# A four-layer graph kernel: the first layer's prologue rewritten

**Profile.** The page is one execution under the profiler, slowest core; times in us unless marked ns, Lnnn a source line. Parts: engine busy times, 40 slices in busy tenths (PEclk is TensorE's granted clock), DMA queues, the critical chain, the costliest instruction groups (busy, mean ns, idle before and its releaser), DMA issues. The chain is left out here.

```text
span 485.1 us, 7605 instructions; the slowest of 8 cores (475.4 to 485.1 us)
## 1 busy us (share of the span) xinstructions
PE 399.0 (82%) x2908; PEld 197.8 (41%) x2908; DVE 319.5 (66%) x556; ACT 308.7 (64%) x472; POOL 199.1 (41%) x148
## 2 busy tenths in 40 slices
PE   1576687999989588999999999998998787688794
PEld 0465223333334234344445353544433344355453
DVE  3158757999994549766666676767631855684583
ACT  3274627888883439766666666767653654885781
POOL 1699209899995016433333333333320331000000
PEclk9988797999999669999999999999999998888788
DMA  3950000000000000000000000000000000000000
GB/s 68 307 103 1 1 2 0 0 1 1 0 0 3 0 0 1 1 1 2 0 1 2 1 1 2 0 1 1 1 2 0 2 1 0 1 0 2 3 1 22
DMA packets 9444, 6.55 MB, mean 14 GB/s; under 512 B 7232, under 2 KB 8384, under 8 KB 9408
## 3 DMA queue, kind: packets, MB, share of 16 engines
q1 hardware_dynamic: 9408, 6.07, 5.1%
HBM read 5.81 MB, written 0.26 MB: 13 GB/s over the span
## 5 line engine op out<-in xcount | busy, mean ns | idle before, releaser
L614 POOL TENSOR_SCALAR l_prob<-l_prob,l_rowinv 128x1024 f32<-128x1024 f32 x72 | 80.6, 1119 | 150.7 <-DVE l_rowinv L610 150.6
L597 DVE CUSTOM_DVE_ANT_0 l_prob<-l_ps_score,mask 128x1024 f32<-128x1024 f32 x72 | 87.9, 1223 | 57.7 <-PE l_ps_score L775 57.5
L604 ACT ACTIVATE l_prob<-l_prob,l_negmax 128x1024 f32<-128x1024 f32 x72 | 82.9, 1152 | 20.9 <-DVE l_negmax L597 20.8
L150 POOL TENSOR_TENSOR l_r<-l_r,l_ex 128x1024 f32<-128x1024 f32 x32 | 75.7, 2388 | 23.1 <-ACT l_ex L547 22.9
L775 PE MATMUL l_ps_score<-xt,y 64*128 64x512 f32 x256 | 72.0, 636 | 1.4 <-DVE y L907 0.9
L636 ACT ACTIVATE l_pt<-l_ps_turn 128x512 f32<-128x512 f32 x72 | 43.0, 598 | 47.1 <-PE l_ps_turn L624 46.5
L624 PEld LDWEIGHTS l_ps_turn<-ident,l_prob 64*128 64x128 f32 x1152 | 46.6, 138 | 57.2 <-issue 43.9
L624 PE MATMUL l_ps_turn<-ident,l_prob 64*128 64x64 f32 x1152 | 49.0, 224 | 13.5 <-DVE l_pt L643 8.9
L651 PE MATMUL l_ps_z<-l_pt,hx 128*64 128x512 f32 x224 | 55.5, 605 | 0.0
L643 DVE COPY l_pt<-l_ps_turn 128x512 f32<-128x512 f32 x72 | 48.7, 676 | 8.8 <-PE l_ps_turn L624 8.7
L541 ACT ACTIVATE l_r<-l_zc,l_nagg 128x1024 f32<-128x1024 f32 x32 | 36.7, 1148 | 15.7 <-DVE l_zc L422 15.7
(11 more groups left out here) (297 smaller groups left out, 604.3 us busy)
## 6 DMA issues: line engine op xcount, KB each, us to landing
pairs<-in_adj_dram SPq DMA_DIRECT2D x4, 1024.0 KB, 11.8
l_ww<-in_L_gnn_Wh_dram SPq DMA_DIRECT2D x2, 256.0 KB, 13.1
x<-in_x_dram SPq DMA_DIRECT2D x1, 256.0 KB, 3.1
l_r<-in_L_gnn_H_dram SPq DMA_DIRECT2D x1, 256.0 KB, 7.9
l_wo<-in_L_gnn_W_out_dram SPq DMA_DIRECT2D x1, 256.0 KB, 13.2
out_dram<-x SPq DMA_DIRECT2D x1, 256.0 KB, 2.6
l_w_in<-in_L_gnn_W_dram SPq DMA_DIRECT2D x4, 16.0 KB, 2.4
l_fcw<-in_L_gnn_fcW_dram SPq DMA_DIRECT2D x2, 32.0 KB, 9.2
```

Of the source, the lines that this page charges most:

```text
L150: nc.gpsimd.tensor_tensor(r[s % 4][:], r[s % 4][:], ex[s % 2][:], ALU.add).then_inc(S["t_done"], 1)
L597: self.nc.vector.tensor_tensor_reduce(out=self.prob[i % 4][:], in0=self.ps_score[i % 2][:], in1=mask, scale=-1.0, scalar=3.0e38, op0=ALU.a ...
L604: self.nc.scalar.activation(self.prob[i % 4][:], self.prob[i % 4][:], ACT.Exp, bias=self.negmax[:, c], scale=-1.0, accum_out=self.rowsum[: ...
L614: self.nc.gpsimd.tensor_scalar(self.prob[i % 4][:], self.prob[i % 4][:], self.rowinv[:, i % 4:i % 4 + 1], 1.0, ALU.mult, ALU.mult).then_in ...
```

**Timings so far.**

- median of 3 runs: 484.57 us (483.13 to 484.91)
- profiled execution: 486.83 us
- its span (slowest core, core 5; the eight: 475.4 to 485.1): 485.1 us
- busy, share of the span: TensorE / VectorE / ScalarE / GpSimd: 82% / 66% / 64% / 41%
- mean granted clock of TensorE, core 5: 0.934

**Computes.**

```python
h = maximum(layernorm(x), 0)                       # x: 8 x 1024 x 64; first of four layers
def L0(x, H, adj, W, W_ind, a_node, a_gn, a_ge, fcW, fcb, av):   # x here is h; N = 1024, E = F = 64
    h = x @ W
    s = leaky_relu(h @ a_node, 0.2)
    alpha = softmax(where(H.T > 0, s, NEG), -1)    # E x N
    agg = alpha @ h                                # E x F
    beta = sigmoid((h @ a_gn)[None, :] + (agg @ a_ge)[:, None])
    all_he = elu(beta[..., None] * h + (1 - beta[..., None]) * agg[:, None, :])
    industry = (adj / maximum(adj.sum(-1), 1)[:, None]) @ (x @ W_ind)
    se = tanh(elu(agg) @ fcW + fcb) @ av
    coefs1 = softmax(where(H > 0, se, NEG), -1)    # N x E
    g = einsum("ne,enf->nf", coefs1, all_he)
    coefs2 = softmax(tanh(stack(industry, g) @ fcW + fcb) @ av, over the two)
    return coefs2[0] * industry + coefs2[1] * g
x = x + L0(h, ...)      # then three attention layers that use adj as a mask
```

**Change tried.** Loads: W comes right behind x, twice for each half of the partitions in one DMA, then the two columns, H, W_ind, the first adjacency block; the small late weights stand behind the first block instead of the second. The norm writes its result twice, into `pair`, so that ScalarE's four doubling copies are gone. The mask of H moves from GpSimd into VectorE's norm, between the variance and the root. The leaky relu is ScalarE's Prelu instead of a copy and a maximum; the softmax over nodes is no longer normalized: a column of ones beside `h_n` brings the sums, and `agg` is divided. The attention masks move from GpSimd to VectorE, the last three behind the loop. `beta`, its high and low parts and the tanh go by halves. One tile `share` gives both `beta*c` and `(1-beta)*c` in one pass. The products of `industry` move into loop steps 3 to 10, one block a step; the row degrees go into the loop, one every third step; the inverse degrees are spread by 16 small products late in the loop. Fourteen filler products are put on TensorE ahead of real ones.

```diff
             sp.dma_start(x[:], x_in.rearrange("b (k p) f -> p (b k) f", p=P)).then_inc(S["x_in"], 16)
+            for rows in rows_of:
+                sp.dma_start(w_in[rows, 0:2, :], W.unsqueeze(1).broadcast_to([F, 2, F])).then_inc(S["w_in"], 16)
...
-            for to, sources, done in ((w_in, (W, W), "w_in"), (both_in, (W, W_ind), "both_in")):
-                for rows in (slice(0, F), slice(F, P)):
-                    for c, src in enumerate(sources):
-                        sp.dma_start(to[rows, c, :], src).then_inc(S[done], 16)
             sp.dma_start(h_rows[:], H.rearrange("(k p) e -> p k e", p=P)).then_inc(S["h_in"], 16)
+            for rows in rows_of:
+                sp.dma_start(w_in[rows, 2, :], W_ind).then_inc(S["ind_in"], 16)
             for i in range(TPH):
-                if i == 2:
+                if i == 1:
                     (loads of fcW, fcb, a_ge, av)
@@ GpSimd
-            nc.gpsimd.tensor_scalar(mask_rows[:], h_rows[:], 0.0, MASKED, ALU.is_le, ALU.mult)
-            (eight times) nc.gpsimd.tensor_scalar(mask[:, k, :], pairs[:, k, :], 0.0, MASKED, ALU.is_equal, ALU.mult)
@@ TensorE
+            keep_busy(ps_d[:, 0:P], 10)
             after("w_in", 4 * 16)
...
-            for m in range(NT):
-                last = each_half(ps_c[:, halves[1]], xw[:, m, 0:F], [adj_t[:, m, c] for c in halves],
-                                 start=(m == 0), stop=(m == NT - 1))
-            last.then_inc(S["ind_raw"], 1)
...
-            after("hlin", 2)
-            after("blo")
-            after("selectors", 2)
-            for s in range(-1, PAIRS + LAG + 1):
+            after("blo", 2)
+            after("selectors", 2)
+            b_in(0)
+            b_in(1)
+            after("c_n")
+            (transposes of c_n)
+            after("zc_done")
+            b_in(2)
...
+            for s in range(2, PAIRS + LAG + 1):
                 (c_in and b_in of the step)
+                if LAG <= s < LAG + NT:
+                    industry(s - LAG)
+                if s == PAIRS - LAG:
+                    (16 products that spread the inverse degrees)
@@ VectorE
+            norm.on_vector(dve, x, hx, pair, mask_members)
...
-            for c in range(2):
-                tt(c_n[:, :, c, :], lc[:], over_e(2), ALU.mult).then_inc(S["c_n"], 1)
+            tt(c_n, lc[:].unsqueeze(2).broadcast_to(twice),
+               lc_stat[:, 2, :].unsqueeze(2).unsqueeze(3).broadcast_to(twice), ALU.mult).then_inc(S["c_n"], 1)
...
-            tt(m1[:], ps_d[0:E, :], beta[0:E, :], ALU.mult).then_inc(S["m1"], 1)
-            tt(c1[:], ps_d[0:E, :], m1[:], ALU.subtract).then_inc(S["c1"], 1)
+            tt(split[:, c], ps_d[:, c], share[:, c], ALU.mult).then_inc(S["split"], 1)      (two halves)
@@ ScalarE
-            for k in range(2, TPH):
-                degree(k)
...
+            for s in range(1, PAIRS + 1):
                 (relu_step(s), exp_step(s - 1))
+                if s % 3 == 1 and 1 <= s <= 22:
+                    degree(s // 3)
@@ LayerNorm.on_vector
+        if meanwhile:
+            meanwhile()
         dve.wait_ge(self.rooted, 1)
...
+                for c in range(2):
+                    last = vector.scalar_tensor_tensor(out=doubled[:, part, c, :], in0=self.rows(hx, k), scalar=0.0,
+                                                       in1=self.over_features(self.rstd, part), op0=ALU.max,
+                                                       op1=ALU.mult)
```

More of the change, by code:

```diff
@@ L78, in layer0 @@
     selector = lambda s: flat(sel[:, s])
-    norm = LayerNorm(nc, ctx, "layer0", squares, eps, first=True)
[L81 to L85, removed]
+    by_rows = lambda t: t.rearrange("p (j m n) -> p m j n", j=2, n=F)
+    turned_into = (ps_a, ps_b, ps_a, ps_b, ps_c, ps_a, ps_c, ps_b)
+    w_st, both_st = flat(w_hl[:, 0:2]), flat(w_hl[:, 1:3])
+    sums, agg_ps, agg_turned, u_ps, se_ps = (ps_d[:, c] for c in (
+        slice(HALF, HALF + F + 1), slice(HALF, HALF + F), slice(0, E), slice(HALF + P, HALF + P + E), slice(P, P + E)))
+    norm = LayerNorm(nc, ctx, "layer0", squares, eps, first=True)
+    names = ("signs shared x_in w_in ind_in h_in late_in const spread hmask w_turned w_copied v_ready v_hi w_hi v_lo w_lo "
+             "hm_turned xt hh ll v lean peak alex al_turned al_out hn hn_out xw_out ht "
+             "ht_out hg agg agg_inv agg_d agg_back agg2 he_ex he_min he_done age_raw age selectors ut ut_out se tanh_b "
+             "beta bhi blo lc mx lcs lce lcsum lcinv c_n c_turned chi split clo bsum lin hlin masked "
+             "turned untied_act untied_dve ind_raw ind_out degrees floored inverted inv_row ind "
              "b_in zc_done r_done ex_done t_done c_in u_done folded "
@@ L129, in _, with select @@
                 pool.wait_ge(S["const"], 6 + k)
[L130 to L144, removed]
-            for c in range(2):
+            def select(c):
                 nc.gpsimd.tensor_copy(sel[:, :, c, :], fold[:, c * PAIRS:(c + 1) * PAIRS].unsqueeze(2)
                                       .broadcast_to([P, PAIRS, F])).then_inc(S["selectors"], 1)
+            select(0)
+            pool.wait_ge(S["w_in"], 4 * 16)
+            nc.gpsimd.tensor_copy(a_rep[:], cols[:].unsqueeze(2).broadcast_to([F, 2, P])).then_inc(S["spread"], 1)
+            pool.wait_ge(S["w_lo"], 1)
+            pool.wait_ge(S["v_lo"], 1)
+            nc.gpsimd.memset(h_n[:, :, F:F + 1], 1.0).then_inc(S["const"], 1)
+            select(1)
+            pool.wait_ge(S["late_in"], 5 * 16)
+            nc.gpsimd.tensor_copy(av_rep[:], av_col[:].broadcast_to([P, P])).then_inc(S["spread"], 1)
+            nc.gpsimd.tensor_scalar(av_neg[:], av_col[:].broadcast_to([P, P]), -1.0, None, ALU.mult)\
+                .then_inc(S["spread"], 1)
             for s in range(PAIRS):
@@ L169, in product, with turn_rows @@
                 return last
-            def turn_rows(k):
+            def turn_rows(k, free):
                 pe.wait_ge(S_in[k // 2], 16)
-                if k >= 2:
-                    after("untied_even" if k % 2 == 0 else "untied_odd", k // 2)
+                after(*free)
                 for m in range(NT):
-                    last = nc.tensor.transpose((ps_d, ps_b)[k % 2][:, m * P:(m + 1) * P],
-                                               pairs[:, k, m * P:(m + 1) * P], ident[:])
-                last.then_inc(S["turned"], 1)
+                    for j, rows in enumerate(rows_of):
+                        last = nc.tensor.transpose(turned_into[k][:, j * HALF + m * F:j * HALF + (m + 1) * F],
+                                                   pairs[rows, k, m * P:(m + 1) * P], ident[rows, rows])
+                        if m == NT - 1:
+                            last.then_inc(S["turned"], 1)
             def each_half(out, lhs_t, rhs, start, stop):
@@ L187, in scores, with industry, b_in, keep_busy @@
                 return nc.tensor.matmul(out, fcw[rows], of[rows], start=True, stop=True)
-            after("w_in", 6 * 16)
+            def industry(m):
+                last = each_half(ps_c[:, halves[1]], xw[:, m, :], [adj_t[:, m, c] for c in halves],
+                                 start=(m == 0), stop=(m == NT - 1))
+                if m == NT - 1:
+                    last.then_inc(S["ind_raw"], 1)
+            def b_in(s):
+                product((ps_a, ps_b)[s % 2], selector(s), (bhl,)).then_inc(S["b_in"], 1)
+            def keep_busy(to, times):
+                for _ in range(times):
+                    nc.tensor.matmul(to, ident[:], ident[:], start=True, stop=True)
             after("const", 5)
+            keep_busy(ps_d[:, 0:P], 10)
+            after("w_in", 4 * 16)
             nc.tensor.transpose(ps_b[0:F, 0:P], w_in[:, 0, :], ident[:]).then_inc(S["w_turned"], 1)
-            after("spread")
-            after("w_copied")
-            nc.tensor.matmul(ps_c[:, 0:2 * P], w_t[:], flat(a_rep[:]), start=True, stop=True).then_inc(S["v_ready"], 1)
             after("hmask")
@@ L199, in _ @@
             last.then_inc(S["hm_turned"], 1)
-            for q, c in enumerate(halves):
-                after("doubled", q + 1)
+            after("spread")
+            after("w_copied")
+            nc.tensor.matmul(ps_c[:, 0:2 * P], w_t[:], flat(a_rep[:]), start=True, stop=True).then_inc(S["v_ready"], 1)
+            for q in range(2):
+                pe.wait_ge(norm.normed, q + 1)
                 for k in range(TPH * q, TPH * (q + 1)):
@@ L227, in _ @@
-            turn_rows(1)
+            after("xw_out")
+            turn_rows(0, ("hn_out", 1))
             after("al_out")
+            after("hn_out")
+            after("const", 8)
             for k in range(NT):
-                last = nc.tensor.matmul(ps_a[:, HALF:HALF + E], h_n[:, k, :], al_t[:, k, :], start=(k == 0),
-                                        stop=(k == NT - 1))
+                last = each_half(sums, al_t[:, k, :], (h_n[:, k, :], h_n[:, k, :]), start=(k == 0), stop=(k == NT - 1))
@@ L232, in _ @@
             last.then_inc(S["agg"], 1)
```

(188 more changed lines are left out.)

240 lines of the change are left out of this document (88 added, 152 removed).

**After the run.** Change in run time: -4.0%.

The changed kernel takes 464.50 us (median of 4 runs, 464.09 to 465.87) against 484.39 us for the kernel before on the same chips. The ratio is 0.9595, with a 95% interval of 0.957 to 0.962: 19.9 us less. The ratios in this document leave out disturbed executions, two of the four with H early on the kernel before (484.35 and 484.15 us, beside 475.22 and 476.71) and one of the four with H behind a block of adjacency (481.91 us).

What follows compares the result with a forecast made beforehand. Up to the loop a chain of waits was taken to bound the layer, in the loop full VectorE and GpSimd. 484.6 - 29 (earlier first addition) + 8 (industry) + 2 (degrees) was given as 465.5 us, range 457 to 475.

Steps and rivals of the forecast that it cites:

- 29 had been forecast: Loop's first addition, at 73.1 us before, should come at about 44 us: 29 us gained.
- The turning of x from 19.1 to about 10.5 us: Prologue, TensorE: with H issued about 4 us earlier and masked on VectorE, the turning starts at about 10.5; 8.5 us gained.
- Some 3 us: Prologue softmax over nodes: leaving it unnormalized and using the Prelu drops some 3 us of passes.
- 3.5 gained: Prologue: the coefficients' two products took 4.68 us beside GpSimd's selectors; one pass without that neighbour takes 1.2, 3.5 us gained.
- About 14 gained: Before the loop: 9.2 us of industry, the degrees, the passes between them and the first zc leave the path; about 14 us.
- The 10 us given back: In the loop: 8 us for industry's blocks on TensorE plus 2 us for the degrees on ScalarE.
- eight steps at 8 us: Loop, TensorE: 0.17 us free a step, an industry block costs 1.15, so eight steps grow by 1.0 each.
- 2 had been forecast: Loop, ScalarE: 0.26 us free a step, a degree costs 1.04; four or five degrees outside TensorE-bound steps cost 2 us.
- The threat named: TensorE at the lower clock in the loop: twenty steps add 30 us, giving 495; slower by over 0.5% had chance 0.06.

**Why the prediction was right.**

The prediction was 465.5 us in a range of 457 to 475; 464.5 us were measured. Its ground was right: the prologue of the first layer is one serial chain of waits, and what leaves it comes off the end, less what the loop takes back. The largest single part of the 19.9 us is the earlier load of H. That step and the mask's move to VectorE, made alone on the kernel before, took off 7.8 us (476.4; by the interval 6.3 to 9.3). With H moved behind one adjacency block in the changed kernel, the mask of H started 8.2 us later and the kernel took 9.6 us more; H was then 3.3 us later than in the kernel before, so this shows that the chain hangs on H, and not what the change gained by it. Then, each undone alone in the changed kernel: the loop's first products ahead of `industry` and the degrees 5.2, the softmax over nodes without its scaled copy, maximum and normalization 4.3, the fillers on TensorE 2.5. The four come to 19.8, or to 21.5 if each is worked out from the ratios. In the mean span of a core the same four come to 7.5 + 3.7 + 4.0 + 2.3 = 17.5 of 17.9 us. That they match the whole so closely is partly chance, since they were taken from two different kernels and never tested in pairs; the one-pass norm and coefficients, the adjacency turned in halves and the attention masks' move were not singled out.

The prediction found what the chain would lose on core 5, the slowest in the trace, and took it off the median time. It came out 1 us from the measured time partly by luck, because errors of both signs met: 3.5 us for a stall that the kernel hardly felt and 1.8 us too many for the first zc stood against 2.5 us of fillers that were not in the sum and 1.3 us more for the softmax. The traced execution was 486.83 us long, 2.4 above the median of 484.39, and core 5 had been late in it. On core 5 the first addition came 31.6 us earlier (73.1 to 41.5), where 29 had been forecast; in the mean of the cores it came 25.9 earlier (68.5 to 42.6). The sum as written, 484.6 - 29 + 8 + 2, is 465.6.

The steps, one by one:

- The turning of x from 19.1 to about 10.5 us, because H is no longer late: it begins at 9.1 to 11.8 on the eight cores, so the time was right. The gain of 8.5 us was that of core 5, where H landed at 15.4 us; in the mean the turning moved by 5.7 (16.2 to 10.5). The run with that part alone gave 7.8.
- "Some 3 us" for the shorter softmax: too small. Put back, it cost 4.3.
- "3.5 gained" because the coefficients' products no longer run beside GpSimd's casts: this step failed as a term of the sum. The pass did fall from 4.68 to 1.23 us on core 5, but in the mean of the cores only from 2.9 to 1.2, as three of the eight had no stall. With the casts alone moved ahead the kernel before took 482.85 us, a ratio of 0.999 (0.996 to 1.001): the mean core gained 1.9 us, the kernel nothing that can be told from zero. I had read the stall off one core and charged it to the kernel.
- "About 14 gained" where the first zc comes ahead of `industry`: from the end of the coefficients' products to the first zc it was 15.9 us on core 5 before and 3.7 after, so 12.2.
- The 10 us given back were 9.3 in the mean of the cores, near in the sum and wrong in the parts. A block of `industry` was priced at 9.20/8 = 1.15 us, eight steps at 8 us. But those 9.20 us had run partly at the lower clock (granted 0.60 from 54 to 60 us); at 2.4 GHz the block held TensorE for 0.91, a step grew from 2.4 to 3.00 us, and the eight steps took 23.9 us on core 4 where eight of 2.38 take 19.0, so they cost about 4.9. In place of the rest stands a term that I had left out: the loop starts with one addition and then 4.1 us of waiting, as the second zc is queued behind the coefficients' passes (it starts 5.4 us after the first, and 1.2 after it before the change). The degrees cost about 1.4 us (on core 4 eighteen steps from 71.4 to 115.6 us took 44.2 us instead of 18 times 2.38), where 2 had been forecast. The three come to 10.4; against them stands the old loop's own slow start, in which one step took 3.3 to 3.9 us.
- The fillers were not in the sum at all. They gave 2.5 us, by the kernel without them.
- The threat named, a loop at the lower clock, did not come: only the first block of `industry` ran at it (1.98 us against 1.08 for the next, on core 4; on core 7 part of the second too, 1.51), and from 54 to 120 us TensorE was granted 1.00 on all eight cores.

What one core does not tell: before, the layer's end differed by 9.7 us between cores (155.6 to 165.3), after by 3.9, and the metric is the slowest. Core 3 gained only 10.0 us in this layer, core 5, the slowest before, 23.0. So the kernel gained 19.9 us where the mean core gained 17.9.

**What to carry to other kernels.**

Where a profile shows a prologue in which every engine idles, price each wait on the chain, and do so on every core and, where there are several traces, in each: a stall of 3 to 4.7 us on five of eight cores was worth 1.9 us to the mean core and nothing measurable to the kernel. Put the small load that everything waits for ahead of the large one; behind one 1 MB block the same 256 KB took 11.2 us from its issue instead of 4.2. When a stage is moved into a loop that already has a full engine, price it at the loop's clock, add the loop's slower start, and do not count the earlier start as the gain: here that move alone started the loop 12.5 us earlier and the loop took 9.2 of them back.

**What the runs showed of the hardware.**

The column of granted clocks can mislead in the first 20 us. These are the busy times of the stretch from 12 to 18 us on core 4, first without fillers and then with them:

```profile
12.00:18.00 6.00, 5.35 (x21) 4.24 (x19) 3.18 (x7) 2.63 (x5) 2.68 (x4) 1.00 1.00 322
```

```profile
12.00:18.00 6.00, 6.00 (x36) 5.68 (x35) 3.08 (x7) 2.52 (x5) 2.68 (x4) 0.71 0.95 315
```

The kernel that ran its projections at 0.63 us shows 1.00, the one that ran them at 0.40 from 15.5 us on shows 0.71. The second figure fits the durations (half of full speed until about 15.5 us, full speed behind it), the first does not. That the column reads 1.00 until the first change of the clock would explain it, and was not tested. The Trainium skill, page "TensorE: Matmul & The Clock Gate", section "Part 1: The HAM clock gate", says that the engine's default state is throttled and that activity releases the throttle. By that rule the fillers' use is no surprise, and the durations agree: the last product of the second projection took 0.63 us without fillers and 0.40 with them, on all eight cores. One program does not make the clock the same everywhere: in the kernel before four cores ran the first projection's last product in 0.63 us and four in 0.40.

GpSimd's two casts of the selectors held VectorE's products of two SBUF operands, its attention masks much less. First core 3 of the kernel before, where both products ran in the middle of a mask, then core 3 of the run in which only the casts had been moved ahead of the masks, where a mask began while the products ran:

```profile
31.28 14.85 POOL L143 TENSOR_SCALAR mask<-pairs 128x1024 bf16<-128x1024 f32 x4
...
43.92 1.28 DVE L392 TENSOR_TENSOR l_r<-l_r,l_lc_stat 128x512 f32<-128x512 f32 x2
```

```profile
43.48 2.12 DVE L392 TENSOR_TENSOR l_r<-l_r,l_lc_stat 128x512 f32<-128x512 f32 x2
```

In the middle of a mask they took 0.64 us each and that mask 4.06 us, where the others took 3.63. The two together took 2.12 us where a mask began at 43.6, between the first and the second, and 4.68 us beside the casts on core 5 of the kernel before, 2.34 each. The Trainium skill, page "SBUF — State Buffer", section "Who interferes with whom", says that a VectorE instruction with two SBUF inputs contends with a GpSimd instruction that reads SBUF. The casts agree with that; the masks, which read SBUF too, agree only in part, since in the middle of one the products lost nothing and the mask 0.43 us.
